# Moving a square one step earlier and splitting the sums of squares over four steps

**Profiler page.** How to read it: one execution, slowest core, us unless ns; L and a number is a source line. 1 busy time by engine, 2 the same in 40 slices (tenths; PEclk the granted TensorE clock), 3 DMA queues, 4 the chain that set the end, 5 groups by cost and what they waited for, 6 DMA issues and landing times.

```text
span 5047.1 us, 103003 instructions
## 1 busy us (share of the span) xinstructions
PE 4688.2 (93%) x28684; PEld 3950.2 (78%) x28684; DVE 4873.5 (97%) x25009; ACT 3028.8 (60%) x8460; POOL 2866.8 (57%) x4758
## 2 busy tenths in 40 slices
PE   5899999999999999999999999999999999999995
PEld 4787887887787888887888788878878878878873
DVE  2899999999999999999999999999999999999996
ACT  2466566566566566566566565665665665665653
POOL 2555655655655655655655555556555556556553
PEclk7999999999999999999999999999999999999996
DMA  3111111112112112112112112112211211211100
GB/s 81 24 29 24 27 28 25 27 24 29 27 22 31 27 22 31 27 23 30 27 23 30 27 23 29 28 23 29 29 23 27 30 22 27 31 23 27 29 16 3
DMA packets 322675, 136.39 MB, mean 27 GB/s; under 512 B 222383, under 2 KB 321621, under 8 KB 321877
## 3 DMA queue, kind: packets, MB, share of 16 engines
q1 hardware_dynamic: 322100, 129.80, 17.6%
HBM read 81.53 MB, written 9.63 MB: 18 GB/s over the span
## 4 chain that ended last, share of the span: by engine, by line
DVE 50%; PE 34%; issue 6%; POOL 5%; ACT 4%; SPq 0%; DMA 0%; POOLq 0%; DVEq 0%; ACTq 0%
DVE sc L1199 24%; DVE m L1194 21%; PE TOKB L345 11%; PE PROJ L378 3%; DVE z L1220 3%; PE AVB L456 3%; PE S L429 2%; PE PROJ L398 2%; PE PTB L441 2%; PE S L424 2%; PE PROJ L387 1%; PE PROJ L411 1%; ACT x_side L671 1%; PE TOKB L354 1%; DVE bn L1141 1%
## 5 line engine op out<-in xcount | busy, mean ns | idle before, releaser
L1199 DVE MATCH_REPLACE8 sc<-m,sc 128x196 f32<-128x196 f32 (+1 forms) x7296 | 2438.4, 337 | 0.0
L1194 DVE MAX8 m<-sc 128x8 f32<-128x196 f32 (+1 forms) x7296 | 2206.7, 341 | 48.3 <-ACT xs L728 48.3
L998 POOL TENSOR_TENSOR xs<-xs,se 128x392 f32<-128x392 f32 x576 | 586.5, 1018 | 1051.0 <-ACT xs L728 1051.0
L735 ACT ACTIVATE z<-z,mn 128x196 f32<-128x196 f32 (+1 forms) x1216 | 547.0, 455 | 443.9 <-DVE mn L1220 441.1
L345 PE MATMUL TOKB<-w_tok,x_side 128*98 128x193 f32 x3072 | 673.9, 373 | 0.0
L1005 POOL TENSOR_TENSOR rv<-rs,mone 128x2 f32<-128x2 f32 (+1 forms) x640 | 446.1, 697 | 396.3 <-ACT z L735 396.3
L345 PEld LDWEIGHTS TOKB<-w_tok,x_side 128*98 128x98 f32 x3072 | 649.5, 307 | 4.3
L378 PE MATMUL PROJ<-xnT,w_qkv 96*128 96x196 f32 x3072 | 604.4, 350 | 3.0 <-ACT xnT L698 0.8
L345 PE MATMUL TOKB<-w_tok,xw 128*98 128x193 f32 x3072 | 564.3, 337 | 29.4 <-DVE w_tok L1121 20.0
L1008 POOL TENSOR_SCALAR z<-z,rv 128x196 f32<-128x196 f32 (+1 forms) x1216 | 542.3, 457 | 63.6
L345 PEld LDWEIGHTS TOKB<-w_tok,xw 128*98 128x98 f32 x3072 | 538.2, 254 | 39.8 <-DVE w_tok L1121 20.3
(11 more groups left out here) (164 smaller groups left out, 7809.3 us busy)
## 6 DMA issues: line engine op xcount, KB each, us to landing
xw<-in_x SPq DMA_DIRECT2D x384, 182.0 KB
qz<-qT SPq DMA_DIRECT2D x768, 48.0 KB, 2.1
out_tokens<-o SPq DMA_DIRECT2D x64, 147.0 KB
xw<-in_x SPq DMA_DIRECT2D x384, 7.0 KB
w_tok<-in_wcorner SPq DMA_DIRECT2D x1, 2304.0 KB
ql<-qT SPq DMA_DIRECT2D x128, 6.0 KB, 1.9
w_qkv<-in_wqkv SPq DMA_DIRECT2D x1, 1728.0 KB
xq<-in_wcenter SPq DMA_DIRECT2D x1, 1152.0 KB
```

Of the source, the lines that this page charges most:

```text
L735: last = A(z[i][0:rows, j, :], z[i][0:rows, j, :], ACT.Exp, bias=mn[i][0:rows, j:j + 1], scale=-1.0, accum_out=rs[i][0:rows, j:j + 1])
L998: ins = P.tensor_tensor(t[:], t[:], m_, ALU.add)
L1194: V.max(top[0:rows, t, :], t_sc[0:rows, j, :]).then_inc(steps, 1)
L1199: V.match_replace(out=t_sc[0:rows, j, :], in_to_replace=top[0:rows, t, :], in_values=t_sc[0:rows, j, :], imm_value=-BIG).then_inc(steps, 1)
```

**Starting point.**

| | before |
|---|---|
| median of 3 runs | 5055.97 us (5054.85 to 5057.74) |
| the profiled execution, its own time | 5048.98 us |
| span in the profile | 5047.1 us |
| VectorE busy | 4873.5 us (97%) |
| TensorE busy | 4688.2 us (93%) |
| ScalarE busy | 3028.8 us (60%) |
| GpSimd busy | 2866.8 us (57%) |

**Task.**

```python
patches = patches.transpose(0, 2, 4, 3, 5, 1).reshape(B, h * w, p * p * C5)
mu = patches.mean(axis=-1, keepdims=True)
var = patches.var(axis=-1, keepdims=True)
xn = (patches - mu) * jax.lax.rsqrt(var + LN_EPS) * ln_gamma + ln_beta
h = jnp.einsum('bnp,dp->bnd', xn, W) + b
...
dots = jnp.where(diag, neg_inf, dots)          # 12 heads, 196 x 196
_, idx = jax.lax.top_k(dots, int(n * 0.75))    # keep 147 of 196
dots = jnp.where(keep, dots, neg_inf) + se     # se: mean of dots over the heads
attn = jax.nn.softmax(dots, axis=-1)
```

**Modification.** The square at step 8, the sums in pieces over four steps.

ScalarE's `square(b + 2)` moves from step 9 to step 8, where it stands behind `gelu` and ahead of `copy_probs` and `take_up`. On GpSimd the first halving is cut in two by rows of pixels (`sums4`), one piece at the end of step 8 and one at the end of step 9; the second (`sums2`) moves to step 0 of the next image, the third (`sums_end`) to step 1. The waits on `sq_step` count three instructions for an image in place of two.

```diff
-                    if g == 9 and ahead:
+                    if g == 8 and ahead:
                         square(b + 2)
                     if not (first and g < 3):
                         copy_probs(*lagging(b, par, g, 3))
...
-            def sums(n):
-
-                pool.wait_ge(squared, n + 1)
-                P.tensor_tensor(xq[0:KWIN, :, 0:4], xq[0:KWIN, :, 0:4], xq[0:KWIN, :, 4:8], ALU.add).then_inc(sq_step, 1)
-                pool.wait_ge(sq_step, 2 * n + 1)
+            def sums4(n, i):
+
+                if i == 0:
+                    pool.wait_ge(squared, n + 1)
+                t = xq[0:KWIN, i * GRID * NBLK // 2:(i + 1) * GRID * NBLK // 2, :]
+                P.tensor_tensor(t[:, :, 0:4], t[:, :, 0:4], t[:, :, 4:8], ALU.add).then_inc(sq_step, 1)
+
+            def sums2(n):
+
+                pool.wait_ge(sq_step, 3 * n + 2)
                 P.tensor_tensor(xq[0:KWIN, :, 0:2], xq[0:KWIN, :, 0:2], xq[0:KWIN, :, 2:4], ALU.add).then_inc(sq_step, 1)
-                pool.wait_ge(sq_step, 2 * n + 2)
 
             def sums_end(n):
+                pool.wait_ge(sq_step, 3 * n + 3)
...
                     if g == 0 and past and follows:
+                        sums2(n)
+                    if g == 1 and first:
+                        sums4(1, 0)
+                        sums4(1, 1)
+                        sums2(1)
+                    if g == 1 and follows:
                         sums_end(n)
-                    if g == 1 and first:
-                        sums(1)
-                        sums_end(1)
...
-                    if g == 9 and left > 1:
-                        sums(b + 2)
+                    if g >= 8 and left > 1:
+                        sums4(b + 2, g - 8)
...
-            sums(0)
+            sums4(0, 0)
+            sums4(0, 1)
+            sums2(0)
             sums_end(0)
```

**Outcome.** Change in run time: +3.1%.

The changed kernel takes 5215.88 us (median), the kernel before beside it 5056.03 us: a ratio of 1.0308, 95% interval 1.0288 to 1.0329, or some 156 us slower. One of its four executions took 17225.48 us at a mean granted clock of 0.482, which the ratio leaves out and the median counts; the other three took 5204.60 to 5219.44 us. The profiled execution spans 5202.7 us where that of before spans 5047.1 us, 155.6 us more.

The account below looks back on a forecast made before the run. The prediction took VectorE, busy 97% of the span, to bound the kernel, with TensorE closely beside it. Its sum was 62 x 0.8 = +50 us, at most 62 x 1.3 = +81 us, giving 5105 us, range 5050 to 5140.

Parts of the forecast that it names:

- TensorE's delay: At step 8 the square (2.80 us) precedes the copy of the probabilities; TensorE's next PTB turn stalls 1.2 to 1.3 us more per image.
- The step that failed: Of the 1.25 us stall per image, 0.8 us on average reach the end: 62 x 0.8 = +50 us, at most +81 us.
- both loops are nearly equal: VectorE's and TensorE's loops are nearly equally long, so TensorE's delay shows soon in the time; VectorE's waits for h made 50.0 us.
- spreading the sums: GpSimd's block of sums, same work spread out, gains little: TensorE waited for its probabilities only 5 times, 17.6 us in all.
- The strongest way to the other side: Slack swallows TensorE's stall, shorter GpSimd blocks bring h earlier, 25 us of repeated waits vanish: about 5031 us; faster given 0.08.

**Why the prediction was wrong.**

Predicted were 5105 us, in a range from 5050 to 5140 us; measured were 5215.88 us. The direction was right, the predicted growth was a third of the measured one.

**The main cause.** The square at step 8 stands ahead of ScalarE's copy of the probabilities, TensorE waits 1.6 us for that copy in each image (99.1 us in 62 waits), and behind the wait TensorE's granted clock falls to half, from 2.4 to 1.2 GHz, in 54 of 64 images (14 before). The low clock, and not the delay as such, makes most of the loss: with seven products whose result nothing reads put into the wait, and the turn as late as with it (1.61 us), the clock fell there in 1 image only, TensorE's own work fell from 4809.9 to 4619.2 us, and the kernel took 5026.17 us in place of 5215.88. The square's move alone, with GpSimd's sums in their old places, took 5198.83 us (1.0281 times before). In the Trainium skill, "TensorE: Matmul & The Clock Gate", the section "What's actually happening" says that the throttled state is the default and activity releases it; the traces agree as to activity, with clocks of 0.50 behind the wait and 1.00 when it is filled.

**TensorE's delay, as forecast.** The prediction said that the copy of the probabilities would end 2.80 us later, and that TensorE's next turn into the shared bank PTB would stall 1.2 to 1.3 us more. In the image looked at, the idle time ahead of that turn went from 0.31 to 1.58 us, 1.27 us more: right.

**The step that failed: what this delay costs.** The prediction reckoned that 0.8 us of the added stall reach the end in each of 62 images, 50 us, and 81 us if all of it did. It priced the delay as time and left out what a wait does to the engine's clock. TensorE's total idle time grew by only 33.9 us, as other waits shrank (those for GpSimd's `hb` by 27.0 us, those at PTB that the profile puts down to no other engine by 48.3 us), while its busy time grew by 121.7 us at the same number of products. The products right behind the wait grew from a mean of 371 to 521 ns (with yt), 383 to 528 (with h) and 373 to 469 (scores of the left-over rows). The warning stood in the profile before: in the 9 us from the start of that turn in one image TensorE was busy all the time, and its granted clock was 0.81, the third figure from the end of this line:

```profile
2553.66:2562.66 9.00, 9.00 (x39) 6.13 (x40) 9.00 (x47) 8.59 (x19) 5.65 (x5) 0.81 0.07 19
```

**How it reached the end.** The prediction said that both loops are nearly equal, so that TensorE's delay would show in VectorE's wait for `h`, the projected tokens, which follow from TensorE's products. That wait grew from 50.0 to 197.1 us in all: right.

**GpSimd's half.** The prediction said that spreading the sums gains little on the path, since TensorE waits for GpSimd's probabilities only 5 times. In the changed kernel it did cost little beside the square: 5215.88 us with it, 5198.83 us without. But the reasoning looked at one neighbour only; TensorE waited for GpSimd elsewhere too in the kernel before (54.1 us for `xf`, 40.3 us for `hb`), and VectorE shares something with it. GpSimd's half alone, with the square left in step 9, took 5141.88 us, 1.0245 times the kernel before beside it, with the clock unharmed at 0.970: VectorE's minimum over two tensors grew from 390 to 468 ns on average, 89.3 us in all, because the moved sum and the addition into `xs` that it pushes back run at the same time as the minimum (164 minimums of more than 400 ns beside such sums and additions, 30 in the kernel before). In the Trainium skill, "SBUF — State Buffer", the section "Who interferes with whom" says that a VectorE instruction with two SBUF inputs contends with a GpSimd instruction that reads SBUF, and that the later one waits; the traces agree (0.65 and 1.17 us for two minimums that take 0.35 us alone), while the eight-fold maximum, which reads the scores alone, took 340 or 341 ns in every kernel.

**The two do not add.** 1.0281 and 1.0245 alone make 1.0308 together (5198.83, 5141.88 and 5215.88 us). In the changed kernel the minimum is at 382 ns and VectorE waits 197.1 us for h: TensorE's loop sets the time, and the collisions cost no more than before (61 long minimums beside GpSimd's sums and additions, together 30.2 us over the usual 345 ns, against 33.7 us). When the square was put behind the copies, with the pieces in place, the clock was back at 0.971, the minimum grew to 493 ns with 189 such meetings, and the kernel took 1.0176 times the time before; with the old sums in that order it took 428 ns and 1.0078 times. So the pieces are a part of that loss. Whether the place of the square adds to it, by the phase between VectorE and GpSimd or otherwise, was not tried by itself and stays open.

**The strongest way to the other side** was put at 5031 us, with the waits for h gone. It did not come by the change, where these waits grew. With the wait filled they were 31.4 us and the time 5026.17 us, but with TensorE's clock at 0.982, so this does not bear out its reasoning.

**What to carry to other kernels.**

Price a wait on a busy TensorE by the granted clock behind it as well as by its length: look at the windows around the place, before and after, and see what the products right behind it cost at either level. When an engine off the path is moved, look for all who share something with it, not only for those who wait for its results: VectorE's instructions with two inputs against GpSimd here. And where undoing one half of a change does not bring the time back, run the other half alone before judging it harmless.

**What the runs showed of the hardware that was not expected.**

A wait of 1.6 us, filled with 1.81 us of products that nothing reads, left the kernel no slower than the one without either (5026.17 us, 0.9943 times the kernel before beside it, 0.9929 to 0.9958), and TensorE's other products took 69.0 us less than in the trace of the kernel before: that one had paid for a low clock too, 325.8 us at half clock against 185.8 us. That such a kernel is faster in general is not shown, since the kernel before itself took 5018.82 us beside the later runs, with single executions of 5011.47 us at a mean clock of 0.977 and 5052.99 us at 0.968.

VectorE's minimum is stretched by GpSimd's instructions at the same time up to some 2 us (1993 ns at the longest with the square behind the copies, 2026 ns in the kernel before), and its mean ran from 376 to 493 ns over kernels with the same work. In every one of them, most of the time that minimums of more than 400 ns took over the usual 345 ns fell on those beside GpSimd's addition into `xs`.
